# Finishing stage: layer-norm scales in batches of four row pairs, and who normalises the rows

### What does this kernel compute?

```python
def _ln(x, g, b):
    mu = jnp.mean(x, axis=-1, keepdims=True)
    var = jnp.mean(jnp.square(x - mu), axis=-1, keepdims=True)
    return (x - mu) * jax.lax.rsqrt(var + EPS) * g + b

# _L0_conv_ref(act = _ln_c(x))
x = _ln(act, ln_g, ln_b)
left = m * (x @ Wl + bl) * jax.nn.sigmoid(x @ Wgl + bgl)
right = m * (x @ Wr + br) * jax.nn.sigmoid(x @ Wgr + bgr)
gate = jax.nn.sigmoid(x @ Wg + bg)
out = jnp.einsum('bikc,bjkc->bijc', left, right)
out = _ln(out, cg, cb)
out = (out @ Wo + bo) * gate

# whole layer
x = x + _L0_conv_ref(_ln_c(x), ...)
t = _to_tokens(x)
t = t + _L0_ffn_ref(_ln_t(t), ...)
# _L0_ffn_ref: logits = t @ gate_w + gate_b for 64 experts, a softmax over all tokens, the 8 best
# tokens of each expert, two matmul layers on their weighted sum, scattered back to those tokens
```

### Which lines change?

The scales of four pairs (48 columns) are worked out at once, in every fourth step. The power with exponent -0.5 is replaced by a first guess made by integer arithmetic on the bits of the value, and two refinement steps, together 11 small GpSimd operations with a drain between each two; with the five before them a batch has 16. The product is turned and its statistics taken five pairs ahead instead of two, and x1 is normalised seven pairs back instead of four. GpSimd normalises both rows of a pair in one operation (before, GpSimd and DVE took one each). The copies of the eight found values and of their places go from DVE to GpSimd. The exponentials are written over the logits. The pipeline drains four steps more.

```diff
+def inverse_root(pool, y, v, a, b):
+
+
+
+    def then():
+        pool.drain()
+
+    pool.tensor_scalar(y.bitcast(U32), v.bitcast(U32), -0.5, float(0x5F1FFFF9), ALU.mult, ALU.add)
+    then()
+    pool.tensor_tensor(a, y, y, ALU.mult)
+    then()
+    pool.tensor_tensor(a, a, v, ALU.mult)
+    then()
+    pool.tensor_scalar(a, a, -0.703952253, 0.703952253 * 2.38924456, ALU.mult, ALU.add)
+    then()
+    pool.tensor_tensor(y, y, a, ALU.mult)
+    then()
+    pool.tensor_tensor(a, y, y, ALU.mult)
+    then()
+    pool.tensor_tensor(a, a, v, ALU.mult)
+    then()
+    pool.tensor_scalar(b, a, 0.375, -1.25, ALU.mult, ALU.add)
+    then()
+    pool.tensor_tensor(b, b, a, ALU.mult)
+    then()
+    pool.tensor_scalar(b, b, 1.0, 1.875, ALU.mult, ALU.add)
+    then()
+    return pool.tensor_tensor(y, y, b, ALU.mult)
+
+
+def half_scale(pool, st, s, done):
 
 
     pool.tensor_tensor(s[:, 1], st[:, :, 1], st[:, :, 4], ALU.subtract)
...
-    pool.tensor_tensor(s[:, 3], s[:, 1], minus_half[:], ALU.pow).then_inc(done, 1)
+    inverse_root(pool, s[:, 3], s[:, 1], s[:, 0], s[:, 2]).then_inc(done, 1)
...
-    LOAD, NORM, TURN, WEIGH = 6, 3, 2, 1
-    ADD, RECORD, NORM1, TURN1, LOGITS, SEARCH, PLACES, EXPS = 1, 2, 4, 5, 6, 7, 8, 8
+    LOAD, PRODUCT, NORM, TURN, WEIGH = 7, 5, 3, 2, 1
+    ADD, RECORD, NORM1, TURN1, LOGITS, SEARCH, PLACES, EXPS = 1, 2, 7, 8, 9, 10, 11, 12
+    BATCH = 4
...
-        st = sb("st3", [P, 2, 2, 2, T, 6])
-        small = sb("small3", [P, 4, 5, 4 * T])
-        minus_half = sb("minus_half3", [P, 4 * T])
+        st = sb("st3", [P, 2, 2, BATCH, 2, T, 6])
+        small = sb("small3", [P, 2, 4, 2 * BATCH * 2 * T])
...
+            def x1_normalise(pair):
+
+                seen = pair + RECORD
+                pool.wait_ge(scales_done, seen.group(BATCH, 3))
+                after(pool, x1T_done, pair.number(-2, 2))
+                at = slice(columns(seen, 1, 0).start, columns(seen, 1, 1).stop)
+                pool.tensor_tensor(x1n[:, pair.k % 2].rearrange("p h t c -> p (h t) c"),
+                                   x1[:, pair.k].rearrange("p h (t c) -> p (h t) c", c=C),
+                                   small[:, slot(seen), 3, at].rearrange("p (n o) -> p n o", o=1)
+                                   .broadcast_to([P, 2 * T, C]), ALU.mult).then_inc(x1n_done, 1)
+
+            def scales(step):
+
+                if (step + PRODUCT).exists():
+                    pool.wait_ge(o_stats, (step + PRODUCT).number(2, 2))
+                elif (step + (PRODUCT + 1 - BATCH)).exists():
+                    pool.wait_ge(o_stats, 2 * HALF)
+                if (step - RECORD).exists():
+                    pool.wait_ge(x1_stats, (step - RECORD).number(2, 2))
+                elif (step - (RECORD + BATCH - 1)).exists():
+                    pool.wait_ge(x1_stats, 2 * HALF)
+                half_scale(pool, st[:, slot(step)].rearrange("p a u h t s -> p (a u h t) s"), small[:, slot(step)],
+                           scales_done)
+
+            def keep_found(pair):
+
+                g, place = pair.group(GROUP), pair.k // GROUP
+                pool.wait_ge(top_found, pair.group(GROUP, 1))
+                pool.tensor_copy(cand_v[:, bass.ds(g, 1), :].rearrange("p g k -> p (g k)"),
+                                 top_v[:, place, :]).then_inc(kept, 1)
+                pool.wait_ge(place_done, pair.group(GROUP, 1))
+                pool.tensor_copy(cand_i[:, bass.ds(g, 1), :].rearrange("p g k -> p (g k)"),
+                                 top_i[:, place, :]).then_inc(kept, 1)
 
             def step(pair):
                 if (pair - ADD).exists():
                     for h in range(2):
                         residual(pair - ADD, h)
                 if (pair - NORM1).exists():
-
-                    after(pool, x1T_done, (pair - NORM1).number(-2, 2))
-                    over_std(pool, pair - NORM1, 1).then_inc(x1n_pool, 1)
-                if (pair + TURN).exists() or (pair - RECORD).exists():
+                    x1_normalise(pair - NORM1)
+                ended = pair - EXPS
+                if ended.exists() and ended.k % GROUP == GROUP - 1:
+                    keep_found(ended)
+                if pair.k % BATCH == BATCH - 1 and ((pair + PRODUCT).exists() or (pair - (RECORD + BATCH - 1)).exists()):
                     scales(pair)
 
-            steps(pool, step, HALF, U, TURN, first=2)
+            steps(pool, step, HALF, U, PRODUCT, first=2, more=4)
 
         @block.tensor
         def _(pe):
...
-                    for stage, at in ((gate, weigh), (tokens, turn), (product, turn), (tokens1, back)):
+                    for stage, at in ((gate, weigh), (tokens, turn), (product, pair + PRODUCT),
+                                      (tokens1, back)):
...
-            def x1_normalise(pair):
-                dve.wait_ge(scales_done, pair.number(1 + RECORD + TURN))
-                after(dve, x1T_done, pair.number(-3, 2))
-                over_std(dve, pair, 0).then_inc(x1n_done, 1)
 
             def x1_records(pair, h):
                 dve.wait_ge(x1_done, pair.number(h + 1, 2))
                 for t in range(T):
-                    last = dve.bn_stats(st[:, (pair.k + RECORD) % 2, 1, h, t, :], x1[:, pair.k, h, t * C:(t + 1) * C])
+                    last = dve.bn_stats(st[:, slot(pair + RECORD), 1, (pair + RECORD).k % BATCH, h, t, :], x1[:, pair.k, h, t * C:(t + 1) * C])
                 last.then_inc(x1_stats, 1)
 
             def product_records(pair, h):
                 dve.wait_ge(oT_done, pair.number(h + 1, 2))
                 for t in range(T):
-                    last = dve.bn_stats(st[:, pair.k % 2, 0, h, t, :], ps_o[h][:, t * C:(t + 1) * C])
+                    last = dve.bn_stats(st[:, slot(pair - PRODUCT), 0, (pair - PRODUCT).k % BATCH, h, t, :], ps_o[h][:, t * C:(t + 1) * C])
                 last.then_inc(o_stats, 1)
 
             def bias(pair, h):
-                s = small[:, (pair.k - TURN) % 4]
+                seen = pair - PRODUCT
+                s = small[:, slot(seen), 3, columns(seen, 0, h)]
                 dve.wait_ge(y_done, pair.number(h + 1, 2))
                 if h == 0:
-                    dve.wait_ge(scales_done, pair.number(1))
+                    dve.wait_ge(scales_done, seen.group(BATCH, 3))
                 y = ps_y[h]
                 for t in range(T):
-                    at = h * T + t
                     last = dve.scalar_tensor_tensor(y[:, t * C:(t + 1) * C], y[:, t * C:(t + 1) * C],
-                                                    s[:, 3, at:at + 1], bo_bc[:], ALU.mult, ALU.add)
+                                                    s[:, t:t + 1], bo_bc[:], ALU.mult, ALU.add)
                 last.then_inc(bias_done, 1)
 
...
-                if pair.exists() or (pair + TURN).exists():
-                    after(dve, scales_done, pair.number(TURN - 1))
+                if (pair + PRODUCT).exists() or (pair - RECORD).exists():
+                    after(dve, scales_done, pair.group(BATCH, 1))
                 for stage, at in ((bias, pair), (apply_gate, pair), (x1_records, pair - RECORD)):
                     if at.exists():
                         for h in range(2):
                             stage(at, h)
-                if (pair - NORM1).exists():
-                    x1_normalise(pair - NORM1)
-                if (pair + TURN).exists():
+                if (pair + PRODUCT).exists():
                     for h in range(2):
-                        product_records(pair + TURN, h)
+                        product_records(pair + PRODUCT, h)
                 ended = pair - SEARCH
                 if ended.exists() and ended.k % GROUP == GROUP - 1:
                     largest(ended)
```

More of the change, by code:

```diff
@@ L73, in exists, with steps @@
         return not isinstance(self.q, int) or 0 <= self.number() < self.count
-def steps(eng, step, count, body, lead, first=1):
+def steps(eng, step, count, body, lead, first=1, more=0):
     for n in range(-lead, first * body):
@@ L83, in steps @@
             step(Step(q, k, body, count))
-    for n in range((whole - 1) * body, (whole + 1) * body):
+    for n in range((whole - 1) * body, (whole + 1) * body + more):
         step(Step(n // body, n % body, body, count))
@@ L288, in norm_scale @@
     pool.drain()
-def half_scale(pool, st, s, minus_half, done):
+def inverse_root(pool, y, v, a, b):
[23 more added lines that the diff above has]
+def half_scale(pool, st, s, done):
     pool.tensor_tensor(s[:, 1], st[:, :, 1], st[:, :, 4], ALU.subtract)
@@ L691, in finish_rows @@
         neg_max = sb("neg_max", [P, 2])
-        exps = sb("exps", [P, GT])
         ps_x = pb("ps3_x", [C, N])
@@ L700, in finish_rows @@
         stored = [sem(f"p3_stored{n}") for n in range(U)]
-        half_set = sem("p3_half")
+        kept = sem("p3_kept")
         st_set = sem("p3_st")
@@ L708, in finish_rows @@
         x1n_done = sem("p3_x1n")
-        x1n_pool = sem("p3_x1n_pool")
         xT_done = sem("p3_xT")
```

(46 more changed lines are left out.)

### What did one profiled run look like?

One profiled execution on the slowest core, in us unless ns is written; L12 is line 12 of the kernel. 1 busy time (PEld: TensorE's weight loads), 2 busy tenths in 40 slices (PEclk: granted clock), 3 DMA queues, 4 the chain that ended last, 5 costly groups with the idle time before them and its releaser, 6 DMA issues. The chain is left out here.

```text
span 3184.9 us, 78032 instructions
## 1 busy us (share of the span) xinstructions
PE 2801.6 (88%) x17591; PEld 2312.9 (73%) x17591; DVE 2652.3 (83%) x7714; ACT 2346.1 (74%) x5479; POOL 1974.4 (62%) x4474
## 2 busy tenths in 40 slices
PE   6999999999997599999998888888888888888835
PEld 4777777777775599999997676676767667676713
DVE  5899999999996477777776999999999999999952
ACT  5999999999996355555556888887888888888720
POOL 4777777777774000000004888888888888888860
PEclk8999999999998799999999999999999999999957
DMA  3888887777777899999988665555555556555436
GB/s 88 238 237 237 237 233 231 231 230 230 231 231 198 337 358 359 359 359 362 361 316 279 191 174 166 169 172 165 174 165 171 170 167 174 163 172 169 139 117 235
DMA packets 861519, 716.01 MB, mean 225 GB/s; under 512 B 19910, under 2 KB 807884, under 8 KB 849164
## 3 DMA queue, kind: packets, MB, share of 16 engines
q1 hardware_dynamic: 809740, 639.20, 65.0%
q10 hardware_dynamic: 51200, 75.51, 6.3%
q0 software_dynamic: 512, 0.53, 0.1%
HBM read 412.49 MB, written 302.25 MB: 224 GB/s over the span
## 5 line engine op out<-in xcount | busy, mean ns | idle before, releaser
L410 DVE SCALAR_TENSOR_TENSOR stage<-ps_w,mask_T,gates 128x256 f32 (+1 forms) x1152 | 496.0, 479 | 96.6 <-ACT gates L517 94.9
L587 ACT ACTIVATE hi<-raw 128x1152 fp32r (+1 forms) x256 | 304.7, 1241 | 287.4 <-PE ps_p L655 237.6
L479 PE MATMUL ps_w<-w_hi,xT_hi 128*128 128x512 f32 x1152 | 506.6, 440 | 3.0 <-DVE xT_lo L397 0.6
L619 DVE TENSOR_TENSOR lo<-raw,hi 128x1152 fp32r<-128x1152 f32 x256 | 336.3, 1355 | 202.1 <-ACT hi L587 147.5
L875 ACT ACTIVATE xn<-x,x_shift,x_scale 128x128 f32<-128x128 f32 x1152 | 482.4, 490 | 13.1 <-DMA x<-in_x_dram 13.1
L302 POOL TENSOR_TENSOR small<-small,minus_half 128x12 f32<-128x12 f32 x196 | 452.4, 2308 | 28.1 <-issue 0.4
L481 PE MATMUL ps_w<-w_hi,xT_lo 128*128 128x512 f32 x1152 | 455.3, 395 | 0.0
L480 PE MATMUL ps_w<-w_lo,xT_hi 128*128 128x512 f32 x1152 | 455.2, 395 | 0.0
L651 PE MATMUL ps_p<-hi 128*128 128x384 f32 x1152 | 391.7, 340 | 64.0 <-DVE lo L619 60.8
L517 ACT ACTIVATE gates<-ps_w 128x256 f32<-128x256 f32 x1152 | 392.7, 376 | 61.3 <-PE ps_w L481 56.5
L502 ACT ACTIVATE xn<-xin,small 128x128 f32<-128x128 f32 x960 | 410.9, 487 | 30.0 <-POOL small L444 19.9
(11 more groups left out here) (177 smaller groups left out, 6448.7 us busy)
## 6 DMA issues: line engine op xcount, KB each, us to landing
sides_scratch<-stage SPq DMA_DIRECT2D x144, 1024.0 KB, 6.7
raw<-sides_scratch SPq DMA_DIRECT2D x96, 1536.0 KB, 8.4
xin<-in_x_dram SPq DMA_DIRECT2D x192, 384.0 KB, 6.9
product_scratch<-prod ACTq DMA_DIRECT2D x128, 576.0 KB, 8.4
prodT<-product_scratch SPq DMA_DIRECT2D x192, 384.0 KB, 4.2
x<-in_x_dram SPq DMA_DIRECT2D x192, 384.0 KB, 4.8
out_dram<-x SPq DMA_DIRECT2D x192, 384.0 KB, 3.2
w_a<-in_L_ffn_weight_dram SPq DMA_DIRECT2D x8, 2048.0 KB, 13.2
```

The lines of the kernel that those rows point to most:

```text
L410: dve.scalar_tensor_tensor(stage[:, bass.ds(buf, 1), t, :, :, ii // 2, :, ii % 2].rearrange("p b s g c -> p (b s g) c"), ps_w[tile][:, 0:2 ...
L479: pe.matmul(dst[:], hi[:, at], w_hi[:], start=True, stop=False)
```

### What were the times without the change?

| what | before |
|---|---|
| median of 3 runs | 3192.24 us (3188.02 to 3192.92) |
| profiled execution, its own time | 3186.64 us |
| its span | 3184.9 us |
| PE (TensorE matmul) busy | 2801.6 us, 88% |
| DVE busy | 2652.3 us, 83% |
| ACT (ScalarE) busy | 2346.1 us, 74% |
| POOL (GpSimd) busy | 1974.4 us, 62% |

### Faster or slower?

Change in run time: +2.4%.

The kernel became slower: 3269.58 us median of 4 runs (3264.59 to 3273.75), against 3192.05 us for the kernel before beside it; the ratio is 1.0245, 95% interval 1.0227 to 1.0263, about 77 us. The profiled execution took 3264.59 us, its span is 3262.9 us.

The account below looks back on a forecast made before the run. TensorE's 6.0 us a pair was to bound the stage; with 0.3 us of burst, about 6.3 instead of 7.0 us, 134 us less for 192 pairs, about 10 us given back at the ends: 3068 us, range 3030 to 3115.

Parts of the forecast that it names:

- GpSimd set the pace before: Finishing stage of the kernel before: GpSimd sets the pace at 7.0 us a pair, DVE busy for 6.6, TensorE for 6.0.
- The batch was put at 6.6 us: GpSimd, once in four pairs: 16 small operations of 0.41 us each take 6.6 us, 1.65 us a pair.
- its late scales: DVE after the batch: 1 to 1.5 us stand out once in four pairs, 0.3 us a pair.
- DVE was to be busy for about 5.9 us a pair: Finishing stage: DVE loses 0.54 us of normalising and the two copies, and needs about 5.9 us a pair.
- the longer start and drain: Ends of the pipeline: twelve steps to drain instead of eight, products five pairs ahead, give back about 10 us.
- The 6.3 us a pair that were forecast: Finishing stage after the change: about 6.3 us a pair, 0.7 us less for 192 pairs, 134 us.
- one DVE step hides it: GpSimd's batch: scales wanted two steps after its last records, so one DVE step of 5 to 6 us hides it.
- TensorE's 6.0 us becomes the floor: Finishing stage after the change: TensorE's 6.0 us a pair bounds it, GpSimd needing about 5.4 and DVE about 5.9.
- The way to the slower side: GpSimd's batch: 0.75 us an operation, burst 12 us, 7.4 us a pair, about 3275 us; slower by over 0.2% 0.05.

### Why was the prediction wrong?

The forecast was 3068 us, a gain of 4%; measured was 3269.58 us, 2.4% slower than the 3192.05 us before.

**The main cause.** GpSimd's batch of scales, 6.29 us once in four pairs, delays the x1 that GpSimd normalises right after it. TensorE needs that x1 in the middle of its step and takes its list in order, so it stands for 3.65 us on the mean (87.6 us in 24 bursts), with the second half of the product's turn behind it; DVE then waits for that half, 4.0 us on the mean (96.7 us in 24 bursts), and the next batch waits for DVE's records of it. The burst is thus a link of a closed loop, 28.6 us for four pairs in the trace and 29.0 us on the mean, against 27.6 us before. With that one normalising put ahead of the burst, into idle time of GpSimd, and nothing else changed, the kernel took 3098.21 us, ratio 0.9698 to the kernel before instead of 1.0245. All other parts of the change (the new leads, the copies, both rows normalised on GpSimd, the burst itself) are still in that kernel, so none of them alone made it slower.

**TensorE's clock is about half of it.** After the wait the granted clock was 0.57 of full speed for 3.8 us (mostly the lower of its two levels, 1.2 of 2.4 GHz), against 1.00 around it, and logits took 1.55 instead of 0.87 us. With 24 idle turns put into the wait the kernel took 3175.68 us, ratio 0.9933: 1.9 us less for four pairs, of the 3.6 us that the moved normalising took off. The lower clock is a consequence of the wait, and it comes back into the same loop. The Trainium skill ("TensorE: Matmul & The Clock Gate", section "Part 1: The HAM clock gate") states that TensorE runs at full or at half rate according to how busy it was before; the trace agrees, with 0.57 behind the wait.

**What the prediction had right.** GpSimd set the pace before, as far as the trace shows it (from 2200 to 2900 us its only wait is 32.8 us of issue, and DVE waited for it); no run tests that. The batch was put at 6.6 us and took 6.29 us; its late scales were to make DVE stand for 1 to 1.5 us, and DVE stood for 1.57 us; DVE was to be busy for about 5.9 us a pair, and it was for 317.90 of 400 us, 5.8 us of a pair's 7.25; the longer start and drain were to cost 10 us of the gain, and cost 12 us. The 6.3 us a pair that were forecast are there once the loop is cut: 6.4 us (1215.5 us for 191 pairs) with the normalising put ahead.

**The step that failed** is "one DVE step hides it": that of the batch's 6.6 us only 1 to 1.5 us stand out, once in four pairs. For the scales themselves it held: the DVE step beside the batch ran through without idle time, and then DVE stood for 1.57 us. But the prediction asked only who reads the scales next, which is DVE, two steps on. It put at nothing the delay of what stands behind the burst in GpSimd's own list, the next x1, and didn't ask who waits for that. Over TensorE's order that delay held up DVE's next step. In the turn of four pairs that was read, DVE's 28.62 us are 23.21 us of work, 1.57 us for the scales, 0.31 us for GpSimd's residual and 3.49 us for TensorE's second product half; the forecast, 6.3 us a pair or 25.2 us for four, had no term for the last. By the means of the whole stage, 29.0 us instead of 25.2 us for four pairs, 48 times, are about 182 of the 202 us by which the forecast missed. "TensorE's 6.0 us becomes the floor" failed too: the loop set the pace instead, and the 6.0 us were no floor, since without the refinement a pair took 5.8 us (1110.4 us for 191 pairs).

**The way to the slower side** that the prediction named gave about 3275 us, close to what was measured, but by another mechanism: small operations of 0.75 us each and a burst of 12 us. The operations started 0.39 us apart (6.29 us for 16). The number was near by chance.

**That the burst counts fully** is shown by the kernel without the refinement, whose batch takes 2.15 us: 2989.73 us, ratio 0.9349, with 5.8 us off four pairs for 4.1 us of operations taken out, and DVE busy for 99% of 500 us of the stage. If DVE's wait for the scales had been the whole cost, at most 1.6 us could have come off. That the 1.6 us beyond the cut are the clock's is likely, since the granted clock was 1.00, but not shown.

**What stays open.** Moving TensorE's turn of x1 to the end of its step removed its wait for GpSimd and brought the clock to 1.00, but the kernel took 3259.99 us. In its trace the two turns in a row make TensorE and ScalarE wait for each other over one PSUM tile (6.83 us a step, 8.47 us in the step with the exponentials), GpSimd waits for those turns, and DVE waits 121.5 of 700 us for the product's halves. That these waits took back the whole gain is read from the trace; no run tests it. That cut says nothing on the loop's price; the cut on GpSimd's side does. A turn moved without tying the two together wasn't tried. With the normalising put ahead, four pairs still take 25.5 us; 1.6 us of that are DVE's wait for the scales, and TensorE's wait for a load (45.0 of 700 us), which that stretch of the changed kernel does not have, wasn't taken apart.

### What carries over to other kernels?

Batching small work saves the engine that does it, but turns an even load into a burst; for a burst, look at everything that stands behind it in the same engine's list, and follow who waits for that, until the chain ends or comes back to the burst. If it comes back, the burst can count in full, as it did here, however idle the engines look (GpSimd fell from 62% to 51% busy while the kernel grew longer). Put what others wait for ahead of the burst, into the time in which the engine waits for its input, and read the granted clock behind such a wait before pricing what TensorE does there.

### What was not expected of the hardware?

- A wait of 3.5 us in one step of four made the next rows of TensorE run at a granted clock of 0.57, and 2.78 us of useless turns in that wait made the whole kernel shorter by 3.1 points of the ratio (1.0245 to 0.9933).
- The length of a wait alone did not tell whether the clock fell. In the kernel with the normalising put ahead of the burst, TensorE waited for a load: after 1.84 us of it (at 2503.74) the granted clock was 0.64 over the next 4.7 us, after 2.54 us (at 2300.70) it stayed at 1.00.
- GpSimd's operations hardly grow from 12 to 48 columns: the tensor-scalar one took 0.20 us at 12 columns and 0.23 us at 48. Eleven of them with their drains, the refined inverse root, take about 4.4 us for 48 columns, where one power took 2.28 us for 12. Normalising two rows in one operation took 1.47 us, where one row took 0.83 us.
